# Attention in rounds of nine steps with one unsplit step, and low parts of four steps in one VectorE operation

## The diff under test

A round has nine steps: one unsplit step (j = 0) and eight split ones. 57 rounds of a batch hold its 512 steps; the last has seven split steps. The unsplit steps are those of one head (`WHOLE_HEAD`) and 25 of another (`MIXED`), whose remaining steps are split and whose two sums are added in PSUM. The ring has eight slots for split steps, and each batch has one slot for its unsplit steps. VectorE makes the low parts of a round in two operations of four steps each (three and four in the last round), written out instead of in a hardware loop. `LEAD` goes from 5 to 6.

```diff
-    NP = 8
-    LEAD = 5
+    NP = 9
+    LEAD = 6
...
+    BATCH_STEPS = H * STEPS
+    ROUNDS = -(-BATCH_STEPS // NP)
+    WHOLE_HEAD, MIXED = H - 1, H - 2
+    MIXED_FROM = ROUNDS - STEPS
+    SPLIT = H - 1
+    ALL_STEPS = B * BATCH_STEPS
...
-        prob = region(64, [NP, 2 * N_BANK])
-        prob_lo = region(160.25, [NP, 2 * N_BANK], BF16)
+        prob = region(64, [NP - 1, 2 * N_BANK])
+        prob_lo = region(160.25, [NP - 1, 2 * N_BANK], BF16)
+        prob_whole = [region(139.5, [2 * N_BANK]), region(156, [2 * N_BANK])]
...
         def step_at(g):
-            r, j = divmod(g, NP)
-            b, rb = divmod(r, ROUNDS // B)
+            b, gb = divmod(g, BATCH_STEPS)
+            r, j = divmod(gb, NP)
             if j == 0:
-                w, step = divmod(rb, STEPS)
-                return b, SPLIT + w, step, b * (H - SPLIT) + w
-            h, step = divmod(rb * (NP - 1) + j - 1, STEPS)
-            return b, h, step, b * SPLIT + h
-        ALL_STEPS = ROUNDS * NP
-        last_step_of = {step_at(g)[:2]: g for g in range(ALL_STEPS)}
+                h, step = (WHOLE_HEAD, r) if r < STEPS else (MIXED, r - STEPS)
+                return b, j, h, step, None
+            h, step = divmod(r * (NP - 1) + j - 1, STEPS)
+            if h == MIXED:
+                step += MIXED_FROM
+            return b, j, h, step, b * SPLIT + h
+        def place_of(g):
+            b, gb = divmod(g, BATCH_STEPS)
+            j = gb % NP
+            return prob[:, j - 1] if j else prob_whole[b]
+        def used_by(g):
+            gb = g % BATCH_STEPS
+            return g - NP if g < BATCH_STEPS or gb >= NP else g - (BATCH_STEPS - (ROUNDS - 1) * NP)
+        last_split, last_whole = {}, {}
+        for g in range(ALL_STEPS):
+            b, j, h, _, _ = step_at(g)
+            (last_split if j else last_whole)[b, h] = g
...
-                act.wait_ge(s["prob_slot_free"], g + 1)
+                act.wait_ge(s["prob_slot_free"], used_by(g) + 1 + NP)
                 sl = 2 * (g % 2)
-                nc.scalar.activation(prob[:, g % NP], psum[:, sl:sl + 2, :].rearrange("p a n -> p (a n)"),
+                nc.scalar.activation(place_of(g), psum[:, sl:sl + 2, :].rearrange("p a n -> p (a n)"),
                                      ACT.Exp, scale=SCALE).then_inc(s["exp_done"], 1)
...
-            with dve.Fori(0, ROUNDS) as i:
-                for first, size in ((1, 1), (2, 2), (4, 2), (6, 2)):
-                    dve.wait_ge(s["exp_done"], i * NP + (first + size + 2))
-                    both = prob[:, first:first + size].rearrange("p a n -> p (a n)")
+            def low_parts(before, groups):
+                for first, size in groups:
+                    dve.wait_ge(s["exp_done"], before + (first + size + 2))
+                    both = prob[:, first - 1:first - 1 + size].rearrange("p a n -> p (a n)")
                     hi = both.bitcast(BF16).rearrange("p (n two) -> p n two", two=2)[:, :, 1]
-                    nc.vector.tensor_tensor(prob_lo[:, first:first + size].rearrange("p a n -> p (a n)"), both, hi, ALU.subtract)\
-                        .then_inc(s["lo_ready"], 1)
+                    nc.vector.tensor_tensor(prob_lo[:, first - 1:first - 1 + size].rearrange("p a n -> p (a n)"), both, hi,
+                                            ALU.subtract).then_inc(s["lo_ready"], 1)
+            for b in range(B):
+                for i in range(ROUNDS - 1):
+                    low_parts(i * NP + b * BATCH_STEPS, ((1, 4), (5, 4)))
+                low_parts(b * BATCH_STEPS + (ROUNDS - 1) * NP, ((1, 3), (4, 4)))
...
             def fold_whole(b, h):
-                pe.wait_ge(s["whole_read"], b * (H - SPLIT) + h - SPLIT + 1)
+                pe.wait_ge(s["whole_read"], 2 * b + 1 + (h == MIXED))
+                bank = 4 + (b * SPLIT + MIXED) % 2 if h == MIXED else 6 + h % 2
                 for t in range(LT):
-                    mm = nc.tensor.matmul(psum[:, 6 + h % 2, t * OC:(t + 1) * OC], whole_out[0:3 * DH + 1, t * P:(t + 1) * P],
-                                          fold[0:3 * DH + 1], start=True, stop=True, skip_group_check=True)
+                    mm = nc.tensor.matmul(psum[:, bank, t * OC:(t + 1) * OC], whole_out[0:3 * DH + 1, t * P:(t + 1) * P],
+                                          fold[0:3 * DH + 1], start=h != MIXED, stop=True, skip_group_check=True)
                 mm.then_inc(s["whole_folded"], 1)
...
             def values(g):
-                b, h, step, n = step_at(g)
-                if step == 0:
+                b, j, h, step, n = step_at(g)
+                first = step == (MIXED_FROM if h == MIXED else 0)
+                if first:
                     pe.wait_ge(s["out_slot_free"], n + 1)
-                r, j = divmod(g, NP)
-                if j in (1, 2, 4, 6):
-                    pe.wait_ge(s["lo_ready"], r * (NP // 2) + j // 2 + 1)
-                hi = prob[:, j].bitcast(BF16).rearrange("p (n two) -> p n two", two=2)[:, :, 1]
+                r = g % BATCH_STEPS // NP
+                if j in ((1, 5) if r < ROUNDS - 1 else (1, 4)):
+                    pe.wait_ge(s["lo_ready"], (b * ROUNDS + r) * 2 + j // 4 + 1)
+                hi = prob[:, j - 1].bitcast(BF16).rearrange("p (n two) -> p n two", two=2)[:, :, 1]
                 for a in range(2):
                     v = v_sb[:, b * KT + 2 * step + a, :]
                     for t in range(LT):
                         q = slice(a * N_BANK + t * P, a * N_BANK + (t + 1) * P)
-                        for part, lhs in enumerate((hi[:, q], prob_lo[:, j, q])):
+                        for part, lhs in enumerate((hi[:, q], prob_lo[:, j - 1, q])):
                             mm = nc.tensor.matmul(psum[:, 4 + n % 2, t * OC:(t + 1) * OC], lhs, v,
-                                                  start=step == 0 and a == 0 and t == 0 and part == 0,
+                                                  start=first and a == 0 and t == 0 and part == 0,
                                                   stop=False, skip_group_check=True)
                 mm.then_inc(s["prob_slot_free"], 1)
@@ -1494,13 +1534,14 @@
             for g in range(ALL_STEPS):
                 if g + LEAD < ALL_STEPS:
                     scores(g + LEAD)
-                if g % NP == 0:
+                if step_at(g)[1] == 0:
                     values_whole(g)
                 else:
                     values(g)
-                for (b, h), last in last_step_of.items():
-                    if h >= SPLIT and g == min(last + NP + NP // 2, ALL_STEPS - 1):
-                        fold_whole(b, h)
+                for b in range(B):
+                    for h in (WHOLE_HEAD, MIXED):
+                        if g == min(last_whole[b, h] + NP + NP // 2, ALL_STEPS - 1):
+                            fold_whole(b, h)
...
```

More of the change, by code:

```diff
@@ L47, in perceiver_block @@
     BOX = DH + H
-    SPLIT = H - H // NP
-    ROUNDS = B * H * STEPS // NP
+    BATCH_STEPS = H * STEPS
[4 more added lines that the diff above has]
+    ALL_STEPS = B * BATCH_STEPS
     RESID_TILES = 124
@@ L273, in step_at @@
         def step_at(g):
-            r, j = divmod(g, NP)
-            b, rb = divmod(r, ROUNDS // B)
+            b, gb = divmod(g, BATCH_STEPS)
+            r, j = divmod(gb, NP)
             if j == 0:
-                w, step = divmod(rb, STEPS)
-                return b, SPLIT + w, step, b * (H - SPLIT) + w
-            h, step = divmod(rb * (NP - 1) + j - 1, STEPS)
-            return b, h, step, b * SPLIT + h
-        ALL_STEPS = ROUNDS * NP
-        last_step_of = {step_at(g)[:2]: g for g in range(ALL_STEPS)}
+                h, step = (WHOLE_HEAD, r) if r < STEPS else (MIXED, r - STEPS)
[15 more added lines that the diff above has]
+            (last_split if j else last_whole)[b, h] = g
+        LATE_PARTS = 4
         BOUND_AT = 2
@@ L383, in _ @@
             load(gate_sb[:], gate_w.rearrange("(c p) e -> p c e", p=P), s["bias_loaded"])
-            sp.wait_ge(s["prob_slot_free"], last_step_of[B - 1, H - 1] + 1 + NP)
+            sp.wait_ge(s["prob_slot_free"], last_whole[B - 1, MIXED] + 1 + NP)
             for b in range(B):
@@ L600, in exponentials @@
                 act.wait_ge(s["scores_ready"], g + 1)
-                act.wait_ge(s["prob_slot_free"], g + 1)
+                act.wait_ge(s["prob_slot_free"], used_by(g) + 1 + NP)
                 sl = 2 * (g % 2)
-                nc.scalar.activation(prob[:, g % NP], psum[:, sl:sl + 2, :].rearrange("p a n -> p (a n)"),
+                nc.scalar.activation(place_of(g), psum[:, sl:sl + 2, :].rearrange("p a n -> p (a n)"),
                                      ACT.Exp, scale=SCALE).then_inc(s["exp_done"], 1)
             def copy_sums(b, h):
-                act.wait_ge(s["prob_slot_free"], last_step_of[b, h] + 1 + NP)
+                if (b, h) == (0, 0):
+                    act.wait_ge(s["late_key_lo"], LATE_PARTS)
+                    act.wait_ge(s["keys_loaded1"], 16 * 6)
+                if (b, h) == (1, 0):
```

(68 more changed lines are left out.)

## The program it belongs to

```python
def _L0_xattn_ref(q, kv, mem, w_q, w_kv, w_concat):
    B, L, D = q.shape
    c = jnp.concatenate([mem, kv], axis=1)      # the context twice
    qh = (q @ w_q).reshape(B, L, N_HEAD, D_HEAD).transpose(0, 2, 1, 3)
    kvp = c @ w_kv
    k, v = (kvp[..., :D_HEAD], kvp[..., D_HEAD:])
    attn_score = jnp.einsum('bhid,bjd->bhij', qh, k) / np.sqrt(D_HEAD)
    attn_prob = jax.nn.softmax(attn_score, axis=-1)
    out = jnp.einsum('bhij,bjd->bhid', attn_prob, v)
    out = out.transpose(0, 2, 1, 3).reshape(B, L, D)
    return out @ w_concat
...
x = x + _L0_xattn_ref(_layernorm(x, axis=-1), ctx_1024, ctx_1024, ...)
x = x + _L0_attn_ref(_layernorm(x, axis=-1), ...)
x = x + _L0_ffn_ref(_layernorm(x, axis=-1), ...)
```

## Baseline

| | |
|---|---|
| time, median of 3 | 1541.08 us (1540.52 to 1541.66) |
| the profiled execution | 1544.37 us, span 1542.3 us |
| TensorE matmuls busy | 1494.9 us (97%) |
| VectorE busy | 1344.9 us (87%) |
| ScalarE busy | 1136.8 us (74%) |
| low parts, VectorE, line 1019 | x512, 1005.7 us busy |
| exponentials, ScalarE, line 603 | x1024, 965.2 us busy |
| granted TensorE clock, mean | 0.987 |

### One profiled run, no edit

How to read it: one execution, slowest core, us unless ns; L and a number is a source line. 1 busy time by engine, 2 the same in 40 slices (tenths; PEclk the granted TensorE clock), 3 DMA queues, 4 the chain that set the end, 5 groups by cost and what they waited for, 6 DMA issues and landing times.

```text
span 1542.3 us, 43464 instructions
## 1 busy us (share of the span) xinstructions
PE 1494.9 (97%) x19290; PEld 990.3 (64%) x19290; DVE 1344.9 (87%) x1152; ACT 1136.8 (74%) x1337; POOL 26.8 (2%) x45
## 2 busy tenths in 40 slices
PE   8999899999999999999999999999999889989998
PEld 6676466666666666666666666666666578766776
DVE  3857999999999999999999999999999977675666
ACT  3455699999999999999999999999999551052111
POOL 1100400000000000000000000000000000000000
PEclk9999899999999999999999999999999899999999
DMA  9747230000000000000000000000000130500001
GB/s 358 273 149 221 57 79 2 2 2 2 2 2 2 2 2 2 2 2 2 2 2 2 2 2 2 2 2 2 2 2 2 59 120 1 146 19 1 0 1 55
DMA packets 38903, 61.42 MB, mean 40 GB/s; under 512 B 3330, under 2 KB 14658, under 8 KB 38466
## 3 DMA queue, kind: packets, MB, share of 16 engines
q1 hardware_dynamic: 38724, 58.71, 11.7%
HBM read 51.27 MB, written 2.10 MB: 35 GB/s over the span
## 4 chain that ended last, share of the span: by engine, by line
PE 91%; DVE 6%; DMA 1%; issue 1%; ACT 1%; SPq 0%; DVEq 0%; ACTq 0%
PE psum L1442 29%; PE psum L1486 28%; PE psum L1235 14%; PE psum L1458 8%; PE psum L1263 3%; PE psum L1276 3%; PE psum L1624 1%; PE psum L1626 1%; DVE late_parts L769 1%; PE psum L1625 1%; DMA resid<-in_x_dram 1%; DMA arena<-in_ctx_dram 1%; DVE arena L758 0%; ACT arena L603 0%; DVE arena L1118 0%
## 5 line engine op out<-in xcount | busy, mean ns | idle before, releaser
L1019 DVE TENSOR_TENSOR arena<-arena 128x2048 bf16<-128x2048 f32 (+1 forms) x512 | 1005.7, 2023 | 30.7 <-ACT arena L603 28.7
L603 ACT ACTIVATE arena<-psum 128x1024 f32<-128x1024 f32 x1024 | 965.2, 1027 | 66.3 <-PE psum L1442 65.8
L1486 PEld LDWEIGHTS psum<-arena 128*128 128x128 bf16 x14336 | 549.4, 98 | 228.4 <-DVE arena L1019 42.5
L1442 PE MATMUL psum<-arena 98*128 98x512 f16 x2048 | 613.9, 381 | 4.8 <-ACT arena L603 3.1
L1486 PE MATMUL psum<-arena 128*128 128x65 f16 x14336 | 585.5, 194 | 1.7 <-DVE arena L1019 1.6
L1235 PE MATMUL psum<-late_parts 128*128 128x512 f32 x864 | 205.5, 395 | 3.6 <-DVE late_parts L769 2.9
L1442 PEld LDWEIGHTS psum<-arena 98*128 98x128 f16 x2048 | 130.9, 98 | 117.7 <-ACT arena L603 112.9
L1235 PEld LDWEIGHTS psum<-late_parts 128*128 128x128 f32 x864 | 162.6, 190 | 38.8 <-DVE late_parts L769 2.5
L1458 PE MATMUL psum<-arena,resid 128*33 128x512 f32 x496 | 131.4, 608 | 0.0
L786 DVE COPY arena<-psum 128x1024 f32<-128x1024 f32 x32 | 39.1, 1222 | 54.5 <-PE psum L1263 54.3
L720 ACT ACTIVATE arena<-psum 128x512 f32<-128x512 f32 x16 | 9.5, 598 | 97.3 <-PE psum L1235 97.3
(11 more groups left out here) (181 smaller groups left out, 665.1 us busy)
## 6 DMA issues: line engine op xcount, KB each, us to landing
arena<-in_ctx_dram SPq DMA_DIRECT2D x32, 1024.0 KB, 7.6
arena<-in_L_attn_w_qkv_dram SPq DMA_DIRECT2D x3, 1024.0 KB, 7.4
resid<-in_x_dram SPq DMA_DIRECT2D x4, 512.0 KB, 9.5
arena<-arena SPq DMA_DIRECT2D x8, 256.0 KB, 4.4
resid<-in_x_dram SPq DMA_DIRECT2D x2, 1024.0 KB, 6.7
arena<-in_L_ffn_Wu_dram SPq DMA_DIRECT2D x8, 256.0 KB, 5.0
arena<-in_L_ffn_Wv_dram SPq DMA_DIRECT2D x8, 256.0 KB, 5.0
arena<-in_L_ffn_Wo_dram SPq DMA_DIRECT2D x2, 1024.0 KB, 8.0
```

Source lines behind the costliest of these rows:

```text
L603: nc.scalar.activation(prob[:, g % NP], psum[:, sl:sl + 2, :].rearrange("p a n -> p (a n)"), ACT.Exp, scale=SCALE).then_inc(s["exp_done"], 1)
L1019: nc.vector.tensor_tensor(prob_lo[:, first:first + size].rearrange("p a n -> p (a n)"), both, hi, ALU.subtract)\
L1442: last = nc.tensor.matmul(psum[:, 2 * (g % 2) + a, :], kparts[0:3 * DH + 2, first:first + P], qparts[0:3 * DH + 2, b * H + h, :], start=Tr ...
L1486: mm = nc.tensor.matmul(psum[:, 4 + n % 2, t * OC:(t + 1) * OC], lhs, v, start=step == 0 and a == 0 and t == 0 and part == 0, stop=False, ...
```

## A guess before measuring

VectorE's low parts with two waits caused by TensorE's order were to bound the loop: 8.86 + 2.2 + 3.1 = 14.2 us a round, 112 such and two short ones 1616 against 1034 us, 582 more: 2125 us, range 2080 to 2320.

## Measured

The kernel now needs 41.7% more time.

| | before | after |
|---|---|---|
| time, median | 1541.37 us (4 runs, 1540.52 to 1543.79) | 2185.8 us (4 runs, 2176.18 to 2192.73) |
| ratio, 95% interval | | 1.4168 [1.4125, 1.4212] |
| span of the profiled execution | 1542.3 us | 2184.6 us |
| TensorE matmuls, VectorE, ScalarE busy | 97%, 87%, 74% | 77%, 62%, 54% |
| low parts: busy, idle just before them | 1005.7 us, 30.7 us | 1008.8 us, 668.9 us |

The account below looks back on a forecast made before the run.

Parts of the forecast that it names:

- What bounds the loop: Attention loop: three engines nearly level, VectorE almost back to back on low parts, 8.06 of 8.08 us a round.
- What an operation over four steps costs: VectorE's low parts: 1.21 + 3 x 1.074 = 4.43 us an operation, two of them 8.86 us a round of nine.
- The two waits of a round: VectorE between wide operations: waits for values, scores, exponential and hand-overs, 2.2 us and then 3.1 us a round.
- The rest of the change: TensorE in the attention loop: 14 unsplit steps removed; a split step needs 0.92 us, an unsplit one 1.51 us.
- The clock, the mis-sized term: TensorE's clock in the loop: mostly holds; at half, at most 3.1 us a round more, up to 2480 us.
- The stretch on which the hope rested: TensorE's clock still stood at 1.00 in a stretch with 2.25 of 5 us busy, then fell to 0.59.
- The way to the other side: Attention loop: VectorE finds its exponentials done, TensorE's 1009 us set the stage, kernel takes 1516 us; chance of faster 0.06.

## Review

### Why the prediction was right in its mechanism and 61 us short

The cause of the loss is the order of TensorE's program together with low parts made in fours. Scores are issued six steps ahead of the values, so that the scores which VectorE's next wide operation needs stand behind values that wait for the operation before it. VectorE, which had run nearly back to back, then waits twice a round for values, scores and an exponential: its idle time ahead of the low parts rose from 30.7 to 668.9 us, while its work there stayed at 1006 to 1009 us, and the kernel went from 1541.4 to 2185.8 us. With the scores issued seven steps ahead and nothing else altered it took 1774.35 us, with eight (and two copies of sums made two steps later) 1600.8 us, and with six steps as in the change but low parts made in twos 1535.1 us.

- *What bounds the loop.* The prediction took the three engines to be nearly level and VectorE to be almost saturated with low parts, 8.06 of 8.08 us a round. The 8.06 is a little high, as operations that run back to back overlap: the page has 1005.7 us for 128 rounds, 7.86 each. Before the change TensorE was the nearest to its limit, busy for 928.1 of the 930 us from 250 to 1180, VectorE for 901.4 and ScalarE for 872.4. But VectorE was close enough for the forecast: in the changed kernel its idle time ahead of the low parts grew by 638 us, and the span by 642.
- *What an operation over four steps costs.* It was worked out as 4.43 us from those over one and two; measured 4.42 to 4.43 us. Fewer, wider operations saved next to nothing: 1008.8 us of work, where the same steps in twos took 1011.5.
- *The two waits of a round.* Forecast 2.2 and 3.1 us; at the upper clock the trace has 2.25 and 3.17. Both moved as the order says when the scores were issued seven steps ahead: the shorter is gone and the longer lasts 2.25 us.
- *The rest of the change.* The 14 unsplit steps that become split ones were priced at 1.51 against 0.92 us on TensorE, which makes 8 us in all. With low parts in twos, where VectorE's waits are gone, the whole rest of the change gave 8 us (0.9948 [0.9931, 0.9964] of the kernel before), which fits that price; no run isolates those steps.
- *The clock, the mis-sized term.* The prediction thought that TensorE's clock would mostly hold and put nothing for it in the likeliest sum of 2125 us. It fell, in part of the rounds: after a wait of 2.21 us the granted clock stood at 0.50, 16 products of the values took 1.05 us in place of 0.67, and a return of 2.25 us became one of 3.06. Of the 227 returns 98 overlap such a stretch, and they are 57 us longer in sum than at the upper clock. With useless score products put into TensorE's waits in 48 of 57 rounds of a batch 16 such returns were left, and the kernel took 2141.6 us, 44 us less. So the clock is most of the 61 us by which the likeliest time was short; the two returns, each a little longer than forecast, added to it. The range of 2080 to 2320 us had been left wide on that side for it. The stretch on which the hope rested, behind the loop of the kernel before, with 2.25 of 5 us busy at a granted clock of 1.00, was read too kindly: TensorE works in it until about 1218.3 us and then stands idle, and the clock falls at 1220.9 us, still in that idle time. TensorE was also busy for more of the loop than forecast, 73% (1220.2 of 1680 us) in place of some 60%.

The Trainium skill, page "TensorE: Matmul & The Clock Gate", section "Part 1: The HAM clock gate", says that the array is throttled by default and that activity releases it, with 1.2 and 2.4 GHz as the two states. The trace agrees as to the two states: the granted clock is 0.50 from 911.7 us, just behind a wait, and 1.00 again from 915.1 us, with TensorE at work all the time between.

- *The way to the other side*, that VectorE finds its exponentials done and the kernel takes 1516 us, was ruled out by the order alone: the scores that a wide operation needed never came ahead of the waiting values. The Trainium skill, page "TensorE: Matmul & The Clock Gate", section "Architectural detail: the array is 16× 32×32, not 1× 128×128", says that TensorE's queue can pull weight loads ahead of matmuls in flight. In this trace that did not help: the loads of the values stood idle for 2.70 us and their matmuls for 2.21 us until the same wide operation ended (926.75 and 926.76 us), and the scores behind them came later still.

### What to carry to other kernels

Before operations of a pipeline are merged, draw the circle from the end of a merged operation to the start of the next through the program order of the other engines: if what the next one needs is issued behind what waits for this one, the whole return is added to every period, however little the return weighed before. A wider operation can thus need a longer lead of its producers: here two more steps of lead brought 2185.8 us down to 1600.8, and pairs at the old lead of six to 1535.1. And where such waits open on TensorE, its clock may fall and lengthen the return itself.

### What the runs showed of the hardware

How often the clock fell differs much between kernels that all make TensorE wait. With the scores issued seven steps ahead TensorE waits for about 1.3 us once a round, and 4 of the 113 returns that were left overlap a stretch at a granted clock of 0.50. The changed kernel has two waits a round, of 1.2 to 2.8 us and most of them above 2, and 98 of 227 returns do (57 us in all). In the old rounds of eight with wide operations TensorE stood idle for 3.73 us once a round, ahead of the longer return (and for about 1 us at most ahead of the other); all 127 of these returns overlap the lower clock and last 4.51 us on average in place of 3.17, and about 168 us went that way (2367.5 us in all). Whether the length of a wait counts, its place or the work between two of them, no run tells apart. Eight products of zeros over 32 rows in the waits did not hold the clock (mean 0.912 against 0.907), and the kernel took 45 us more; six repeated score products over 98 rows of real data held it in most rounds (mean 0.974) and gave 44 us back.
